# Two stages of a fused graph and language tower: the edge scores' product moved to ScalarE, and one query-key projection in place of two

**Trace summary.** How to read it: one execution, slowest core, us unless ns; L and a number is a source line. 1 busy time by engine, 2 the same in 40 slices (tenths; PEclk the granted TensorE clock), 3 DMA queues, 4 the chain that set the end, 5 groups by cost and what they waited for, 6 DMA issues and landing times. The chain is left out here.

```text
span 2921.2 us, 63066 instructions
## 1 busy us (share of the span) xinstructions
PE 2275.8 (78%) x25655; PEld 1795.6 (61%) x25655; DVE 2246.4 (77%) x4534; ACT 1286.9 (44%) x1812; POOL 437.6 (15%) x464
## 2 busy tenths in 40 slices
PE   2787899277885558796989898999938949996678
PEld 1455578266774334796989898899926624332555
DVE  3899999988877258469999999999953852666478
ACT  0343479266772002554655555565514321334233
POOL 0000000000004600541101001010044400100046
PEclk9999999588996678897999999999958965998589
DMA  2888920000003100331232323223230000000000
GB/s 79 253 279 281 294 73 1 0 1 1 1 1 114 24 0 1 95 132 58 100 115 96 112 97 112 94 103 120 79 111 7 1 1 0 0 0 0 0 9 29
DMA packets 78590, 209.87 MB, mean 72 GB/s; under 512 B 22598, under 2 KB 40390, under 8 KB 74696
## 3 DMA queue, kind: packets, MB, share of 16 engines
q1 hardware_dynamic: 70024, 180.27, 19.2%
q10 hardware_dynamic: 2304, 25.17, 2.1%
q0 software_dynamic: 6144, 3.03, 0.7%
HBM read 170.24 MB, written 38.14 MB: 71 GB/s over the span
## 5 line engine op out<-in xcount | busy, mean ns | idle before, releaser
L1695 PE MATMUL s_row_ps<-s_table,s_hot 128*128 128x96 bf16 x18432 | 821.8, 210 | 89.1 <-DVE s_hot L1780 67.2
L1695 PEld LDWEIGHTS s_row_ps<-s_table,s_hot 128*128 128x128 bf16 x18432 | 817.2, 100 | 93.7 <-issue 71.1
L272 PE MATMUL s_dist_ps<-s_gap,s_pick 128*128 128x256 f32 x2048 | 498.8, 396 | 20.2 <-ACT s_gap L288 20.2
L288 ACT ACTIVATE s_gap<-s_query,s_negkey 128x256 f32<-128x256 f32 x1024 | 429.7, 503 | 143.1 <-PE s_dist_ps L272 132.3
L272 PEld LDWEIGHTS s_dist_ps<-s_gap,s_pick 128*128 128x128 f32 x2048 | 387.9, 195 | 128.3 <-ACT s_gap L288 55.3
L1792 DVE COPY_PREDICATED s_got<-s_masks,s_row_ps 128x128 f32<-128x128 uint8 x1536 | 317.1, 302 | 69.9 <-PE s_row_ps L1695 68.6
L1750 ACT ACTIVATE s_hot<-s_square,ones 128x2048 bf16<-128x2048 bf16 x128 | 255.9, 1999 | 184.1 <-PE s_row_ps L1695 183.9
L1744 ACT ACTIVATE s_square<-s_code,s_minus_name 128x2048 bf16<-128x2048 f16 x128 | 256.0, 2000 | 100.4 <-DMA s_code<-code_row 86.2
L1731 POOL TENSOR_TENSOR s_product<-s_got,s_att 128x1024 f32<-128x1024 f32 x32 | 83.3, 2605 | 760.7 <-DVE s_hot L1780 720.0
L1780 DVE TENSOR_SCALAR s_hot<-s_code,s_code_name 128x2048 bf16<-128x2048 f16 x256 | 181.9, 759 | 5.6 <-DMA s_code<-code_row 5.6
L673 DVE SCALAR_TENSOR_TENSOR s_kept<-s_hi,s_half_p,s_row_ps 128x1024 f16<-128x1024 uint8 x128 | 163.3, 1276 | 0.0
(11 more groups left out here) (454 smaller groups left out, 3193.5 us busy)
## 6 DMA issues: line engine op xcount, KB each, us to landing
s_lo<-lo_row SPq DMA_DIRECT2D x128, 512.0 KB, 5.6
s_code<-code_row SPq DMA_DIRECT2D x128, 512.0 KB
slot_rows<-s_rows ACTq DMA_DIRECT2D x16, 1536.0 KB, 5.3
s_hi<-hi_row SPq DMA_DIRECT2D x256, 64.0 KB, 4.0
s_words_i<-in_tokens SPq DMA_DIRECT2D x1, 4096.0 KB, 11.8
start_rows<-s_got SPq DMA_DIRECT2D x4, 1024.0 KB, 7.7
s_dst_rows<-start_rows SPq DMA_DIRECT2D x1, 4096.0 KB, 12.5
s_x_t<-x_rows SPq DMA_DIRECT2D x1, 4096.0 KB, 13.8
```

The lines of the kernel that those rows point to most:

```text
L272: nc.tensor.matmul(self.dist_ps[row % 2][:, :], self.pick[:, HALF - 1 - u:3 * HALF - 1 - u], self.gap[:, n % self.AHEAD], start=False, sto ...
L288: self.nc.scalar.activation(self.gap[:, n % self.AHEAD], self.query[:, row // 4], ACT.Relu, bias=self.negkey[:, n:n + 1]).then_inc(self.ga ...
L1695: last = nc.tensor.matmul(row_ps[half][:, k, 0:SLOTS * GF], hot[:, half, m, k * P:(k + 1) * P], table[:, s, m].rearrange("p k f -> p (k f) ...
```

**Starting point.**

| what | value |
|---|---|
| time, median of 3 (lowest to highest) | 2922.18 us (2920.59 to 2925.79) |
| profiled execution: its time, its span | 2922.97 us, 2921.2 us |
| aggregation, stretch 1500 to 2100 us: TensorE's waits for the compares of L1780 | 53.8 us, 24 times, the longest 3.8 us |
| the same stretch 1900 to 2100 us: VectorE busy, granted TensorE clock | 198.43 of 200 us, 1.00 |
| GpSimd's 32 products (L1731) on the whole | 83.3 us |
| projections, stretch 2390 to 2480 us: TensorE busy, granted TensorE clock | 85.64 of 90 us, 0.50 |
| column attention, stretch 2480 to 2700 us: granted TensorE clock | 0.91 |
| the transposes ahead of the projections (128 rows of contraction): weight loads, four in a row, at 2376.72 us and at 2380.40 us | 0.61 us, 0.36 us |

**Reference program.**

```python
# graph layer: 262144 edges and 8192 loops, 4 heads of 4 values
h = (x_flat @ W_gat).reshape(M, HEADS, NUM_EXPERTS)
a_src = (h * att_src).sum(-1)
a_dst = (h * att_dst).sum(-1)
e = leaky_relu(a_src[src] + a_dst[dst], 0.2)
# ... softmax over the edges of each dst, then the weighted sum of h[src]

# column attention, 8 sentences of 1024 nodes
q = x @ Wq.T
k = x @ Wk.T
v = x @ Wv.T
s = (einsum('bnd,bmd->bnm', q, k) - (1.0 - mask) * 1e10) * scale
s = softmax(s, axis=1)
return einsum('bnm,bmd->bnd', s, v)
```

**Change tried.** In `aggregate` the product with `att_src` goes from GpSimd (two instructions of 128 x 1024 per block) to ScalarE: 16 activations per block, one for each of the 16 values, each over the 128 columns of the block with that value's weight as the scale. Eight are issued in each of the two groups ahead of the block's first step.

In `project_columns` the weights of q and k are multiplied once, and only x times that product is projected; k is x itself, copied by ScalarE. The contraction of the projections has 128 rows, of which the lower 64 are zero in x and in the weights. The loop over the sentences is written out, and q and v have more PSUM buffers.

```diff
 aggregate, gpsimd:
-                pool.wait_ge(loaded, 16)
-                for b in range(EDGE_BLOCKS):
-                    pool.wait_ge(taken, 2 + (b + 1) * PER_BLOCK)
-                    if b:
-                        pool.wait_ge(step, b * STEPS_B - STEPS_B + 1)
-                    for j in range(2):
-                        part = slice(j * EB // 2, (j + 1) * EB // 2)
-                        pool.wait_ge(hot_ready, (GROUPS - 1) * min(edges_at(b) + j, COL_GROUPS))
-                        nc.gpsimd.tensor_tensor(product[:, part], got[:, b % RING, part], att[:, :].unsqueeze(1).to_broadcast([P, EB // 2, GF]),
-                                                ALU.mult).then_inc(multiplied, 1)
 aggregate, scalar:
+                def weigh(b, first):
+                    act.wait_ge(taken, 2 + (b + 1) * PER_BLOCK)
+                    if b:
+                        act.wait_ge(step, b * STEPS_B - STEPS_B + 1)
+                    for f in range(first, first + GF // 2):
+                        nc.scalar.activation(product[:, :, f], got[:, b % RING, :, f], ACT.Copy, scale=att[:, f:f + 1]).then_inc(multiplied, 1)
+
+                act.wait_ge(loaded, 16)
                 for g in range(edges_at(EDGE_BLOCKS - 1) + PER_BLOCK + 1):
                     if g + 2 < COL_GROUPS:
                         apart(g + 2)
                     if g + 1 < COL_GROUPS:
                         together(g + 1)
+                    for b in range(EDGE_BLOCKS):
+                        if g in (edges_at(b) - 2, edges_at(b) - 1):
+                            weigh(b, (g - edges_at(b) + 2) * GF // 2)
 aggregate, vector:
-                        dve.wait_ge(multiplied, 2 * (b + 1))
+                        dve.wait_ge(multiplied, GF * (b + 1))
 project_columns:
+                nc.gpsimd.memset(x[D:P, :, :], 0.0).then_inc(padded, 1)
 scalar:
+                for s in range(BATCH):
+                    if s >= 2:
+                        act.wait_ge(q_done, 2 * (s - 1))
+                        act.wait_ge(v_done, s - 1)
+                        act.wait_ge(k_kept, s - 1)
+                    nc.scalar.copy(x[0:D, s % 2].rearrange("d (p t) -> d t p", t=TILES),
+                                   x_t[:, :, s * WIDE:(s + 1) * WIDE]).then_inc(x_ready, 1)
+                    act.wait_ge(x_ready, s + 1)
+                    nc.scalar.copy(k[:, s * SEQ:(s + 1) * SEQ], x[0:D, s % 2]).then_inc(k_kept, 1)
 tensor:
-                        for j in range(4):
-                            pe.wait_ge(in_read, i * 10 + (half * 5 + j + 2))
-                            pe.sem_inc(go, 1)
-                            nc.tensor.matmul(in_ps[j][0:D, :], wqkv[:, j // 2], x[:, half, j % 2 * 512:(j % 2 + 1) * 512],
-                                             start=True, stop=True).then_inc(in_done, 1)
+                for j in range(2):
+                    last = nc.tensor.transpose(w_ps[:, j], wqk_t[:, j], c.ident[0:D, 0:D])
+                last.then_inc(turned, 1)
+                pe.wait_ge(turned_sb, 1)
+                nc.tensor.matmul(m_ps[:, :], wqk[:, 0], wqk[:, 1], start=True, stop=True).then_inc(crossed, 1)
...
+                    for j in range(2):
+                        n = 2 * s + j
+                        if n >= 4:
+                            pe.wait_ge(q_read, n - 3)
+                        nc.tensor.matmul(q_ps[n % 4][:, :], w_score[:, :], x[:, s % 2, j * 512:(j + 1) * 512], start=True, stop=True).then_inc(q_done, 1)
+                    if s >= 2:
+                        pe.wait_ge(v_read, s - 1)
+                    for m in range(KT):
+                        last = nc.tensor.matmul(v_ps[s % 2][:, m], x[:, s % 2, m * P:(m + 1) * P], w_value[:, :], start=True, stop=True)
+                    last.then_inc(v_done, 1)
```

More of the change, by code:

```diff
@@ L1785, in take @@
                     if b >= RING and at == 0:
-                        dve.wait_ge(multiplied, 2 * (b - RING + 1))
+                        dve.wait_ge(multiplied, GF * (b - RING + 1))
                     HC = GC // 2
@@ L2249, in project_columns @@
     with Stage(nc, c) as ctx:
-        wqkv, x = ctx.sb("wqkv", [D, 3, D]), ctx.sb("x", [D, 2, SEQ])
-        in_ps = [ctx.ps(f"in_ps{j}", [P, 512]) for j in range(5)]
-        loaded, x_ready, in_done, in_read, go = map(ctx.sem, ("loaded", "x_ready", "in_done", "in_read", "go"))
+        sb, sem = ctx.sb, ctx.sem
+        wqk_t, wqk = sb("wqk_t", [D, 2, D]), sb("wqk", [D, 2, D])
+        w_score, w_value = sb("w_score", [P, D]), sb("w_value", [P, D])
+        x = sb("x", [P, 2, SEQ])
+        w_ps, m_ps = ctx.ps("w_ps", [D, 2, D]), ctx.ps("m_ps", [D, D])
+        q_ps = [ctx.ps(f"q_ps{j}", [D, 512]) for j in range(4)]
+        v_ps = [ctx.ps(f"v_ps{j}", [P, KT, D]) for j in range(2)]
+        loaded, value_in, padded, turned, turned_sb, crossed, score_ready, x_ready, q_done, q_read, v_done, v_read, k_kept = map(
+            sem, ("loaded", "value_in", "padded", "turned", "turned_sb", "crossed", "score_ready", "x_ready", "q_done", "q_read",
+                  "v_done", "v_read", "k_kept"))
         with nc.Block() as block:
@@ L2256, in _ @@
             def _(sp):
-                load_all(sp, [(wqkv[:, j], w[n]) for j, n in enumerate(("l1_wq_t", "l1_wk_t", "l1_wv_t"))], loaded)
+                load_all(sp, [(wqk_t[:, j], w[n]) for j, n in enumerate(("l1_wq_t", "l1_wk_t"))], loaded)
+                sp.dma_start(w_value[0:D, :], w["l1_wv_t"]).then_inc(value_in, 16)
+            @block.gpsimd
+            def _(pool):
+                nc.gpsimd.memset(x[D:P, :, :], 0.0).then_inc(padded, 1)
             @block.scalar
             def _(act):
[L2261 to L2265, removed]
+                for s in range(BATCH):
[7 more added lines that the diff above has]
+                    nc.scalar.copy(k[:, s * SEQ:(s + 1) * SEQ], x[0:D, s % 2]).then_inc(k_kept, 1)
@@ L2267, in _ @@
             @block.tensor
             def _(pe):
[L2269 to L2273, removed]
-                        for j in range(4):
-                            pe.wait_ge(in_read, i * 10 + (half * 5 + j + 2))
-                            pe.sem_inc(go, 1)
-                            nc.tensor.matmul(in_ps[j][0:D, :], wqkv[:, j // 2], x[:, half, j % 2 * 512:(j % 2 + 1) * 512],
-                                             start=True, stop=True).then_inc(in_done, 1)
[L2279 to L2284, removed]
+                pe.wait_ge(loaded, 32)
@@ new lines, in _ @@
+                for j in range(2):
[3 more added lines that the diff above has]
+                nc.tensor.matmul(m_ps[:, :], wqk[:, 0], wqk[:, 1], start=True, stop=True).then_inc(crossed, 1)
+                pe.wait_ge(score_ready, 3)
+                pe.wait_ge(value_in, 16)
+                pe.wait_ge(padded, 1)
+                for s in range(BATCH):
+                    pe.wait_ge(x_ready, s + 1)
+                    for j in range(2):
[8 more added lines that the diff above has]
+                    last.then_inc(v_done, 1)
@@ L2286, in _ @@
             @block.vector
             def _(dve):
[L2288 to L2296, removed]
+                nc.vector.memset(w_score[D:P, :], 0.0).then_inc(score_ready, 1)
@@ new lines, in _ @@
+                nc.vector.memset(w_value[D:P, :], 0.0).then_inc(score_ready, 1)
+                dve.wait_ge(turned, 1)
+                nc.vector.tensor_copy(wqk[:, :, :], w_ps[:, :, :]).then_inc(turned_sb, 1)
+                dve.wait_ge(crossed, 1)
+                nc.vector.tensor_copy(w_score[0:D, :], m_ps[:, :]).then_inc(score_ready, 1)
+                for s in range(BATCH):
+                    for j in range(2):
+                        n = 2 * s + j
+                        dve.wait_ge(q_done, n + 1)
+                        nc.vector.tensor_copy(q[:, n * 512:(n + 1) * 512], q_ps[n % 4][:, :]).then_inc(q_read, 1)
+                    dve.wait_ge(v_done, s + 1)
+                    nc.vector.tensor_copy(v[:, s], v_ps[s % 2][:, :, :]).then_inc(v_read, 1)
```

**Predicted.** The prediction took VectorE to bound the aggregation and TensorE, at half the clock, the projections. From 2922 us it took 50 us for the aggregation and 45 us for the projections: 2827 us, range 2803 to 2862 us.

**Effect.**

| | before | after |
|---|---|---|
| time, median (lowest to highest) | 2921.66 us (2920.59 to 2925.79) | 2787.84 us (2783.26 to 2804.43) |
| profiled execution: its time, its span | 2922.97 us, 2921.2 us | 2804.43 us, 2802.7 us |

The executions after the change differ by up to 21 us among each other, and the profiled one is the longest of those timed.

A forecast was written before the change was run, and what follows sets the result against it.

The forecast's parts named there:

- two terms too small: The forecast's two gains: 50 us in the aggregation and about 45 us in the projections.
- the stalls themselves: Aggregation: each of 32 GpSimd products holds VectorE's scans up by about 2.1 us, 67 us in all, not all coming back.
- new waits: Aggregation: an unsized deduction from the gain per block, leaving 50 us.
- busy without a gap: Aggregation: VectorE is the bound, busy 198.43 of 200 us, with TensorE waiting for its compares.
- the 0.3 to 0.4 us estimated: Aggregation: time of each of 16 ScalarE activations per block, about 6 us per block, fitting some 20 us idle.
- The danger that was named: Aggregation: activations ahead of the next one-hots hold TensorE up 7 us per block, projection clock stays at half: about 2945 us.
- the bound, as the prediction said: Aggregation: where blocks follow every eight groups (52.6 us), TensorE becomes the bound at 49.3 us.
- the likelier case: Projections: the clock rises, a sentence costs about 3.7 us on TensorE, gain about 45 us; 70% for that.
- the weights' product ahead of the loop: Projections: multiplying the weights before the loop over sentences costs about 4 us, taken off the gain.
- an inference from neighbouring stages: Projections: clock probably rises, as 128-row transposes before sped up and attention after runs at 0.91; 64-row projections stayed at 0.50.

The follow-up runs named there:

- The product alone: The kernel of after with `project_columns` as it was before, so only the aggregation's product moves to ScalarE: 2852.85 us, ratio 0.9773.
- the projections alone: The kernel of before with the new `project_columns`, the aggregation's product staying on GpSimd: 2884.77 us, ratio 0.9854.

**Why the prediction was wrong: the right direction and causes, two terms too small.**

**The main cause.** Between the two profiled executions the aggregation became 76 us shorter (947.8 to 872.1 us) and the projections 52 us (89.6 to 37.7 us). In the aggregation GpSimd's product held VectorE's scans up: a scan that takes 0.53 us took up to 2.65 us when a product of some 2.4 us ran, twice per block. With the change and a GpSimd product beside it that nobody reads, the aggregation went back to 944.1 us, so GpSimd's work, not ScalarE's, decides. The Trainium skill, "SBUF — State Buffer", section "Who interferes with whom", says that a VectorE instruction with two inputs in SBUF contends with a GpSimd instruction that reads SBUF, and that the ports they share are an exclusive lock. The trace agrees, and shows it for a scan: the longest is 2.65 us beside GpSimd, and 0.54 us without it.

**The step that failed.** For the aggregation the prediction counted the stalls themselves, 4.2 us for each of eleven blocks and 1 to 3 us for the other five, took something off for new waits, and came to 50 us; 76 us were measured. The stalls were sized right: VectorE's scans fell from 12.4 to 8.1 us per block. What it put at nothing is what the stalls did to TensorE. They made the compares late, and TensorE sat idle behind them, up to 3.8 us at a time. Once per steady block of seven groups its granted clock then fell to 0.50 (1.2 GHz) for some 6 us, so that a group of lookups came late and VectorE sat idle for 2.4 us behind it. Without the stalls this wait is gone: a steady block went from 51.2 to 44.9 us, by 6.3 us, of which 4.0 us are VectorE's shorter work and 2.3 us its idle time. A block of the kernel before in which the clock stayed at 1.00 took 48.9 us, and one at 0.93 with the same work of VectorE 51.1 us; no run held the clock by itself. The prediction took VectorE to be busy without a gap, from a stretch in which blocks have eight groups and the granted clock was 1.00 (198.43 of 200 us). Where most blocks lie VectorE was busy 290.96 of 307.10 us, at a granted clock of 0.93. In all, ten intervals of seven groups gave 52.9 us, the five behind them 18.3 us, and the start of the stage, for which the prediction had no term, 4.5 us.

**The new waits** that the prediction subtracted hardly came. ScalarE's short activations take 0.43 us each in a row (eight in 3.42 us), more than the 0.3 to 0.4 us estimated, 6.8 us per block. But its idle time took them up: VectorE waited for a product once in the whole stage, 2.9 us. The danger that was named, ScalarE holding TensorE up by 7 us per block, did not occur: TensorE's waits for the compares fell to 1.9 us per block of seven groups, and where blocks have eight it was busy 146.88 of 146.88 us. There it became the bound, as the prediction said, and the gain of 3.6 us (52.6 to 49.0 us) was less than the stalls of 4.3 us.

**The projections** went as in the likelier case: 3.79 us per sentence where 3.7 us were forecast, at a granted clock of 0.91 in place of 0.50. The forecast gain of 45 us, measured 51.9 us, was less than its own terms give: eight sentences of 10.75 us that become 3.7 us are 56 us, and less 4 us for the weights' product ahead of the loop 52 us; the prediction does not say what the other 7 us were kept for. The terms themselves were off in opposite ways: the product cost 0.6 us, since the loop's first matmul came 4.2 us after the stage began against 3.6 us before, and the first sentence ran mostly at the low clock, with 6.0 us of matmuls. That the 128 rows raise the clock was an inference from neighbouring stages, and it held: with the same matmuls over 64 rows the clock was 0.51 and the stage 62.8 us, at TensorE busy for 58.56 us of it. So of the 51.9 us the zero rows gave 25.1 us, and the dropped projection with the rewritten loop 26.8 us. The Trainium skill, "TensorE: Matmul & The Clock Gate", section "What's actually happening", has the clock follow from how busy TensorE has been lately. The trace of before agrees only in part: an engine busy for 85.64 of 90 us stayed at 1.2 GHz, so being busy is not the whole of it, and the measurement decides.

**What is left open.** The column attention, whose code did not change, took 190.0 to 191.5 us in four profiles and 203.6 to 203.7 us in two, by whether it kept half the clock for about 10 or for about 40 us at its start; both were seen behind the new projections. In the profile of the change it lost 12.2 us of the gain. The median is 17 us shorter than that execution, which would fit the shorter attention in most others; none of these was traced, but the mean granted clock on record is 0.885 and 0.884 for the two executions of 2804.4 and 2803.6 us, and 0.890 to 0.893 for the four of 2783.3 to 2793.4 us. The product alone gained 69 us and the projections alone 37 us, which do not add up to 134 us, while their stages (78 and 52 us in the traces) come close to it. With the projections alone the profiled execution had the long attention, and three of four had its time. Why three executions with the product alone were 6 to 19 us longer than the profiled one stays open, as does what decides the attention's clock.

**What to carry to other kernels.**

When two engines feed each other through double buffers, a stall on the one that bounds is idle time of the other, and what that does to the other's clock can come back as a wait of the first: 2.3 us here on 4.0 us of stalls per block of seven groups. It need not: in blocks of eight groups, where the clock stayed at 1.00, the gain was less than the stalls. So price a removal by the whole block, with both engines' waits and the granted clock, and not by the stall alone. Read busy share and clock in the stretch where most of the work lies; 5% of idle time there is part of the gain. A slow instruction of an idle engine is not free when a neighbour's instruction grows by nearly its length (2.1 us beside a product of 2.4 us): compare the same instruction with and without it, and move the work to an engine beside which it does not grow.

**What the runs showed of the hardware that was not expected.**

Zero rows added to a contraction pay when they raise the clock: the same 164 matmuls took 62.8 us of stage with 64 rows at 0.51 and 37.7 us with 128 rows at 0.91. A fully busy TensorE can stay at the low clock: right behind projections whose last 12 us were granted 1.00 the attention ran at 0.5 to 0.6, and with TensorE busy for 6.00 of each 6 us it stayed at 0.50 for the 30 us from 2360 to 2390 us in one profile, while in another it was back at 1.00 after some 12 us. The first 6 of those 30 us, and 6 us about as far behind the start of the attention in the other profile:

```profile
2360.00:2366.00 6.00, 6.00 (x9) 1.95 (x8) 1.51 (x5) 0.78 (x2) 0.29 (x1) 0.50 0.00 0
...
2428.00:2434.00 6.00, 6.00 (x16) 2.01 (x15) 3.99 (x12) 1.66 (x4) 0.86 (x3) 1.00 0.00 0
```

In the aggregation, 3.76 us without work were followed by some 6 us at 0.50, though TensorE was busy for 5.91 of them. And a GpSimd product and a VectorE scan can hold each other up either way round: five scans beside a product mostly took 4.15 us and the product 2.4 us, but in one block of the change with a product beside it the scans took 2.06 us and the product 3.86 us.
